# Macaron block on eight cores: the order of every engine's work, the PSUM regions and the split of the elementwise work redone

## What was changed

No operation is added or dropped but 11 more warm-up products (29 for 18). The order of calls on TensorE, ScalarE, VectorE and GpSimd is new, and so are the PSUM region of most uses and the event that frees each, and the lists that give a piece to an engine. `split_low` and `add_bias` now take the engine as an argument. The core of the diff:

```diff
-NORM_BY = ["act", "dve", "dve", "dve", "act", "dve", "dve", "dve", "dve", "act", "dve", "act", "dve", "act", "dve", "dve"]
-NORM_A_BY = ["act", "dve", "dve", "dve", "act", "dve", "act", "act"]
-MIX_LOW_BY = {"k": ["pool", "pool", "pool", "pool", "pool", "pool", "pool", "dve"], "r": ["pool", "pool", "pool", "pool", "pool", "pool", "dve", "dve"]}
-ACT_LOW_BY = ["dve", "dve", "pool", "pool", "dve", "pool", "pool", "dve"]
-ADD_BY = ["dve", "dve", "pool", "pool", "pool", "dve", "pool", "pool", "pool", "pool", "dve", "pool", "dve", "pool", "dve", "dve", "dve"]
-HEADS_HIGH_BY = ["dve", "dve", "act", "dve"]
+NORM_BY = ["dve", "act", "act", "dve", "act", "act", "act", "act", "dve", "act", "act", "dve", "act", "act", "dve", "act"]
+NORM_A_BY = ["dve", "dve", "act", "dve", "dve", "dve", "act", "act"]
+MIX_LOW_BY = {"k": ["dve", "pool", "dve", "pool", "pool", "pool", "dve", "dve"], "r": ["pool", "pool", "pool", "pool", "pool", "pool", "pool", "dve"]}
+ACT_LOW_BY = ["dve", "dve", "dve", "dve", "dve", "dve", "dve", "dve"]
+ADD_BY = ["dve", "dve", "pool", "pool", "pool", "dve", "dve", "pool", "dve", "dve", "dve", "dve", "dve", "pool", "dve", "dve", "dve"]
+BIAS_BY = ["pool", "pool", "pool", "pool"]
+HEADS_HIGH_BY = ["act", "dve", "act", "dve"]
...
-            ("turn_f", 0): (ps_a, None), ("turn_f", 1): (ps_c, None), ("turn_f", 2): (ps_b, gated.at(0)),
-            ("turn_f", 3): (ps_a, gate_made.at(1)), ("turn_f", 4): (ps_b, zt_l_made.at(1)),
-            ("turn_f", 5): (ps_a, x2_made.at(1)), ("turn_f", 6): (ps_c, zt_l_made.at(3)),
...
+            ("turn_f", 0): (ps_a, None), ("k", 0): (ps_b, None), ("turn_f", 1): (ps_a, mixed["r"].at(0)),
+            ("r", 0): (ps_c, None), ("v", 0): (ps_b, relu_made.at(0)), ("k", 1): (ps_c, gate_made.at(0)),
+            ("r", 1): (ps_a, mixed["r"].at(1)), ("turn_f", 2): (ps_b, gated.at(0)),
+            ("v", 1): (ps_c, relu_made.at(1)), ("turn_a", 0): (ps_a, gate_made.at(1)),
+            ("k", 2): (ps_b, mixed["r"].at(2)), ("r", 2): (ps_a, zt_l_made.at(0)),
+            ("turn_f", 3): (ps_b, relu_made.at(2)), ("heads", 0): (ps_c, gated.at(1)),
...
+            ("v", 5): (ps_c, gate_made.at(5)), ("turn_f", 7): (ps_b, mixed["r"].at(6)),
+            ("k", 6): (ps_a, gated.at(4)), ("k", 7): (ps_c, gated.at(5)), ("r", 6): (ps_a, relu_made.at(6)),
+            ("v", 6): (ps_b, mixed["r"].at(7)), ("r", 7): (ps_a, gate_made.at(6)), ("v", 7): (ps_c, relu_made.at(7)),
...
+        def split_low(eng, w):
+            eng.wait_ge(*w_high_made[w].at(0))
+            eng.tensor_tensor(WL[w][:, :, :], raw[w][:, :, :], WH[w][:, :, :].bitcast(F32),
+                              ALU.subtract).then_inc(w_low_made[w].sem, 1)
+
+        def add_bias(eng, b):
+
+            eng.wait_ge(*bo_in_done.at(0))
+            for h in range(2):
+                eng.wait_ge(*shared_at(za_made, NORM_A_BY, 2 * b + h))
+            eng.tensor_tensor(res[b][:, :, :], res[b][:, :, :], bo_all[:, :].unsqueeze(1).to_broadcast([P, T, C]),
+                              ALU.add).then_inc(bias_added[BIAS_BY[b]].sem, 1)
 
...
-            warm(18)
+            warm(29)
             pe.wait_ge(constants_in.sem, 16)
-            turn_f(0, 0); turn_f(0, 1); warm(8); k_high(0, 0); k_high(0, 1); turn_f(1, 0); turn_f(1, 1); k_low(0)
+            turn_f(0, 0); turn_f(0, 1); warm(8); k_high(0, 0); k_high(0, 1); k_low(0); turn_f(1, 0); turn_f(1, 1)
...
-            k_high(7, 1); k_low(7); r_high(7, 0); v_low(6, 0); v_low(6, 1); r_high(7, 1); r_low(7); v_high(7, 0)
-            v_high(7, 1); v_low(7, 0); v_low(7, 1)
+            k_high(1, 1); k_low(1); r_high(1, 0); turn_f(2, 0); turn_f(2, 1); r_high(1, 1); r_low(1); v_high(1, 0)
+            gram(0); v_low(1, 0); turn_a(0); turn_corner(0); v_high(1, 1); v_low(1, 1); gram_wk(0); k_high(2, 0)
+            scores(0); k_high(2, 1); k_low(2); sum_scores(0); r_high(2, 0); r_high(2, 1); spread_attention(0)
...
+            r_high(5, 1); v_high(4, 0); r_low(5); v_high(4, 1); v_low(4, 0); v_low(4, 1); v_high(5, 0); v_low(5, 0)
+            v_high(5, 1); v_low(5, 1); turn_f(7, 0); turn_f(7, 1); k_high(6, 0); k_high(6, 1); k_low(6)
+            k_high(7, 0); k_high(7, 1); k_low(7); r_high(6, 0); r_high(6, 1); r_low(6); v_high(6, 0); v_high(6, 1)
+            v_low(6, 0); v_low(6, 1); r_high(7, 0); r_high(7, 1); r_low(7); v_high(7, 0); v_low(7, 0); v_high(7, 1)
+            v_low(7, 1)
...
-            split_high("fk"); normalize_f(0, 0); split_high("fv"); split_high("fr"); scale(0, "k", 0); scale(0, "k", 1)
-            split_high("k"); mix_high(0, "k", 0); mix_high(0, "k", 1); scale(0, "r", 0); scale(0, "r", 1); split_high("o")
-            mix_high(0, "r", 0); scale(1, "k", 0); mix_high(0, "r", 1); scale(1, "k", 1); relu(0); scale(1, "r", 0)
-            square_high(0); square(0); mix_high(1, "k", 0); scale(1, "r", 1); mix_high(1, "k", 1); make_gate(0)
...
+            split_high("fk"); normalize_f(0, 1); scale(0, "k", 0); scale(0, "k", 1); split_high("fr")
+            mix_high(0, "k", 0); mix_high(0, "k", 1); split_high("fv"); scale(0, "r", 0); scale(0, "r", 1)
+            normalize_f(1, 0); mix_high(0, "r", 0); mix_high(0, "r", 1); relu(0); scale(1, "k", 0); scale(1, "k", 1)
+            square_high(0); square(0); mix_high(1, "k", 0); mix_high(1, "k", 1); scale(1, "r", 0); make_gate(0)
+            scale(1, "r", 1); normalize_f(2, 0); mix_high(1, "r", 0); mix_high(1, "r", 1); normalize_f(2, 1)
...
+            mix_high(6, "r", 1); scale(7, "k", 0); scale(7, "k", 1); mix_high(7, "k", 0); mix_high(7, "k", 1)
+            relu(6); scale(7, "r", 0); scale(7, "r", 1); square_high(6); relu(7); square(6); mix_high(7, "r", 0)
+            mix_high(7, "r", 1); square_high(7); make_gate(6); square(7); make_gate(7)
...
-            stats("1", 0, 0); stats("1", 0, 1); one_less_mu(); moments("1", 0); stats("1", 1, 0); split_low("fk")
-            stats("1", 1, 1); normalize_f(0, 1); moments("1", 1); stats("1", 2, 0); split_low("fr"); mix_prev(0, "k", 0)
-            mix_prev(0, "k", 1); normalize_f(1, 0); normalize_f(1, 1); mix_prev(0, "r", 0); mix_prev(0, "r", 1)
-            stats("1", 2, 1); stats("1", 3, 0); mix_prev(1, "k", 0); stats("1", 3, 1); moments("1", 2)
-            mix_prev(1, "r", 0); moments("1", 3); mix_prev(1, "k", 1); act_low(dve, 0); mix_prev(1, "r", 1)
...
-            apply_gate(5, 0); apply_gate(5, 1); mix_prev(7, "r", 0); mix_low(dve, 7, "k"); mix_prev(7, "r", 1)
-            add_ffn(dve, 5, 0); mix_low(dve, 7, "r"); apply_gate(6, 0); add_ffn(dve, 6, 0); apply_gate(6, 1)
-            act_low(dve, 7); apply_gate(7, 0); add_ffn(dve, 7, 0); apply_gate(7, 1); add_ffn(dve, 7, 1); apply_gate(7, 2)
-            add_ffn(dve, 7, 2)
+            stats("1", 0, 0); stats("1", 0, 1); moments("1", 0); one_less_mu(); normalize_f(0, 0); stats("1", 1, 0)
+            stats("1", 1, 1); mix_prev(0, "k", 0); mix_prev(0, "k", 1); moments("1", 1); mix_low(dve, 0, "k")
+            mix_prev(0, "r", 0); mix_prev(0, "r", 1); normalize_f(1, 1); split_low(dve, "fr"); stats("1", 2, 0)
+            stats("1", 2, 1); stats("1", 3, 0); mix_prev(1, "k", 0); moments("1", 2); mix_prev(1, "k", 1)
+            act_low(dve, 0); stats("1", 3, 1); mix_prev(1, "r", 0); apply_gate(0, 0); apply_gate(0, 1)
+            mix_prev(1, "r", 1); add_ffn(dve, 0, 0); add_ffn(dve, 0, 1); stats("a", 0, 0); stats("a", 0, 1)
...
+            mix_prev(6, "r", 1); act_low(dve, 5); apply_gate(4, 0); apply_gate(4, 1); normalize_f(7, 0)
+            apply_gate(5, 0); mix_low(dve, 6, "k"); apply_gate(5, 1); mix_prev(7, "k", 0); mix_prev(7, "k", 1)
+            mix_low(dve, 7, "k"); add_ffn(dve, 4, 0); add_ffn(dve, 4, 1); add_ffn(dve, 5, 0); add_ffn(dve, 5, 1)
+            mix_prev(7, "r", 0); mix_prev(7, "r", 1); act_low(dve, 6); apply_gate(6, 0); mix_low(dve, 7, "r")
+            act_low(dve, 7); apply_gate(6, 1); add_ffn(dve, 6, 0); apply_gate(7, 0); add_ffn(dve, 7, 0)
+            apply_gate(7, 1); apply_gate(7, 2); add_ffn(dve, 7, 1); add_ffn(dve, 7, 2)
 
...
-            root("1", 0); split_low("fv"); root("1", 1); split_low("k"); mix_low(pool, 0, "k"); split_low("o")
-            mix_low(pool, 0, "r"); root("1", 2); root("1", 3); mix_low(pool, 1, "k"); mix_low(pool, 1, "r"); root("a", 0)
-            add_bias(0); add_ffn(pool, 1, 0); add_ffn(pool, 1, 1); mix_low(pool, 2, "k"); root("a", 1)
-            mix_low(pool, 2, "r"); add_bias(1); mix_low(pool, 3, "k"); act_low(pool, 2); mix_low(pool, 3, "r")
-            add_ffn(pool, 2, 0); act_low(pool, 3); root("a", 2); add_bias(2); root("2", 0); add_ffn(pool, 3, 0)
-            add_ffn(pool, 3, 1); root("a", 3); mix_low(pool, 4, "r"); mix_low(pool, 4, "k"); add_bias(3); root("2", 1)
-            add_ffn(pool, 4, 0); mix_low(pool, 5, "k"); add_ffn(pool, 4, 1); mix_low(pool, 5, "r"); root("2", 2)
-            mix_low(pool, 6, "k"); root("2", 3); act_low(pool, 5); add_ffn(pool, 5, 1); act_low(pool, 6)
-            add_ffn(pool, 6, 1)
```

(96 more changed lines are left out.)

41 lines of the change are left out of this document (3 added, 38 removed).

## What the kernel has to compute

```python
# x: (32, 512, 256) float32, weights 256 x 256
def layernorm(x): return (x - mean(x)) / sqrt(var(x) + 1e-5)
def ffn(x, W_r, W_k, W_v, mu_r, mu_k):
    x_prev = x shifted by one token, zeros first
    xr = mu_r * x + (1 - mu_r) * x_prev
    xk = mu_k * x + (1 - mu_k) * x_prev
    return sigmoid(xr @ W_r.T) * (square(relu(xk @ W_k.T)) @ W_v.T)
def attn(x, Wq, Wk, Wv, Wo, bo):          # 16 heads of 16
    q, k, v = x @ Wq, x @ Wk, x @ Wv
    energy = einsum('nahd,nbhd->nab', q, k)
    out = softmax(energy / 4) applied to v, per sequence a 16 x 16 attention
    return out @ Wo + bo
x = x + 0.5 * ffn(layernorm(x)); x = x + attn(layernorm(x)); x = x + 0.5 * ffn(layernorm(x))
```

## Where the time went without the edit

| | value |
|---|---|
| time, median of 3 runs | 170.79 us (169.37 to 170.91) |
| span of the profiled execution, slowest core | 169.8 us (cores 164.7 to 169.8) |
| TensorE busy with products | 145.7 us, 86%, 1016 |
| VectorE busy | 137.0 us, 81%, 289 |
| ScalarE busy | 97.6 us, 57%, 162 |
| GpSimd busy | 85.5 us, 50%, 62 |
| warm-up products on `blank` | 9.4 us of TensorE's time |
| TensorE waits for the first z_f | 4.1 us |

### One profiled run, no edit

One profiled execution on the slowest core, in us unless ns is written; L12 is line 12 of the kernel. 1 busy time (PEld: TensorE's weight loads), 2 busy tenths in 40 slices (PEclk: granted clock), 3 DMA queues, 4 the chain that ended last, 5 costly groups with the idle time before them and its releaser, 6 DMA issues.

```text
span 169.8 us, 3560 instructions; the slowest of 8 cores (164.7 to 169.8 us)
## 1 busy us (share of the span) xinstructions
PE 145.7 (86%) x1016; PEld 133.9 (79%) x1016; DVE 137.0 (81%) x289; ACT 97.6 (57%) x162; POOL 85.5 (50%) x62
## 2 busy tenths in 40 slices
...
DMA packets 5825, 6.52 MB, mean 38 GB/s; under 512 B 560, under 2 KB 4912, under 8 KB 5808
## 3 DMA queue, kind: packets, MB, share of 16 engines
...
## 4 chain that ended last, share of the span: by engine, by line
PE 56%; DVE 18%; issue 11%; DMA 6%; ACT 3%; POOL 1%; SPq 1%; DVEq 0%; ACTq 0%; POOLq 0%
PE ps_d L382 6%; DMA w_fv<-in_f_wv 6%; PE ps_b L312 6%; PE ps_d L326 6%; PE ps_a L312 5%; PE ps_b L320 5%; PE ps_c L312 5%; PE ps_c L320 4%; PE ps_a L320 4%; DVE spread L752 4%; PE ps_b L446 3%; DVE z_f L676 3%; DVE z_a L676 2%; PE ps_b L289 2%; DVE gate L710 2%
## 5 line engine op out<-in xcount | busy, mean ns | idle before, releaser
L256 POOL TENSOR_TENSOR res<-res,gate 128x512 f32<-128x512 f32 x9 | 13.2, 1471 | 18.3 <-DVE gate L710 18.3
L834 POOL TENSOR_TENSOR rstd<-var,minus_half 128x4 f32<-128x4 f32 x8 | 8.5, 1067 | 26.6 <-DVE var L672 26.6
L676 DVE TENSOR_SCALAR z_f<-res,neg_mean,rstd 128x256 f32<-128x256 f32 x22 | 17.9, 861 | 0.8 <-POOL rstd L834 0.7
L663 DVE BATCH_NORM_STATS2 stats<-res 128x6 f32<-128x256 f32 x32 | 11.8, 414 | 5.7 <-DMA res<-in_x 5.0
L843 POOL TENSOR_TENSOR res<-res,bo_all 128x1024 f32<-128x1024 f32 x4 | 9.9, 2484 | 7.2 <-DVE z_a L676 4.6
L231 POOL TENSOR_TENSOR mix0k_l<-mix0k,mix0k_h 128x1024 fp32r<-128x1024 f32 x4 | 9.6, 2410 | 7.1 <-ACT mix0k_h L543 7.1
L382 PE MATMUL ps_d<-z_a 128*128 128x256 f32 (+1 forms) x64 | 11.2, 328 | 0.1
L289 PE MATMUL ps_a<-constants,z_f 128*128 128x128 f32 x32 | 6.5, 317 | 5.5 <-ACT z_f L507 4.1
L238 POOL TENSOR_TENSOR act_l<-act_k,act_h 128x1024 fp32r<-128x1024 f32 x4 | 11.2, 2792 | 0.0
L382 PEld LDWEIGHTS ps_d<-z_a 128*128 128x128 f32 x64 | 10.0, 191 | 1.1 <-issue 0.3
L570 ACT ACTIVATE gate<-ps_a 128x1024 f32<-128x1024 f32 x5 | 5.1, 1027 | 9.8 <-PE ps_a L320 9.8
...
## 6 DMA issues: line engine op xcount, KB each, us to landing
...
```

Of the source, the lines that this page charges most:

```text
L256: eng.tensor_tensor(stream, stream, gate[q % 2][:, part, :], ALU.add).then_inc(added[ADD_BY[2 * q + h]].sem, 1)
L663: dve.bn_stats(stats_of[n, b][:, t, :], res[b][:, t, :]).then_inc(stat[n].sem, 1)
L676: dve.tensor_scalar(z[:, t, :], res[b][:, t, :], neg_mean[n, b][:, t:t + 1], rstd[n, b][:, t:t + 1], ALU.add, ALU.mult).then_inc(made.sem, 1)
L834: pool.tensor_tensor(rstd[n, b][:, :], var[n, b][:, :], minus_half[:, :], ALU.pow).then_inc(rstd_made[n].sem, 1)
```

## A guess before measuring

TensorE was taken as the bound from 50 to 150 us, the start as hanging on VectorE and what is queued ahead. 1 + 0.5 + 2 + 1 is 4.5 us, plus about 0.5 us: 165.8 us, between 161 and 171.5.

## Measured

Run time went down by 10.0%.

The kernel after took 153.07 us (median, 152.63 to 153.28) against 170.85 us of before in the same series (169.37 to 171.55). The ratio is 0.900, with a 95% interval of 0.896 to 0.904: 17.8 us less. The forecast was 165.8 us.

The account below looks back on a forecast made before the run.

Parts of the forecast that it names:

- I estimate VectorE's total as unchanged: VectorE's whole busy time: 11 us of new work against 8.6 us of z tiles given away, predicted to stay unchanged.
- 2 us for its chain links: VectorE's links in the chain of waits in the first 50 us, predicted to be 2 us shorter.
- About 0.5 us of middle stalls: Stalls in the middle of the kernel, predicted to give about 0.5 us on top of the other terms.
- 3.5 us in all: The start: 1 us for rounding w_fv later, 0.5 us for the warm-up, 2 us for VectorE's chain links.
- TensorE is the bound in the middle: Between 50 and 150 us: TensorE was said to be the bound, idle for little there.
- The term for the clock: The start: eleven more warm-up products fill TensorE's wait for the first z_f, clock granted earlier, about 0.5 us.
- The term for w_fv: The start: ScalarE rounds w_fv later, not before scaling for pass 0, so its 9.84 us load matters less; about 1 us.
- The end: Last V product finishes its first half before the second, so one gate and its addition go under TensorE: about 1 us.
- The strongest way to the other side: PSUM regions rotate afresh: a gate or zt_l 1 us late at some six places costs 6 us, giving 172 us.

## Afterwards

### Why the prediction was wrong

The direction was right, the size was not: 5 us less was forecast, 17.8 us less measured, 170.85 to 153.07 us.

**The main cause.** The new call orders and the new lists of who does what keep TensorE supplied only together, and neither does it alone. With the new lists in the old orders the kernel took 170.85 us, with the new orders and the old lists 179.47 us, with both 153.07 us. TensorE's idle time fell from 24.1 to 9.9 us, and its busy time by 4.1 us. In the new orders the ten z tiles that went from VectorE to ScalarE are the largest part: with those (and one copy) back, and nothing else changed, the kernel took 169.64 us, 16.6 us more. With GpSimd's eleven pieces of mix_l, act_l and additions back it took 161.89 us, 8.8 us more. The two add up to 25.4 of the 26.4 us that the new orders lose with all the old lists. (Eight halves of z_f went to ScalarE and two came back, and one half of z_a came: ten tiles in all. Eleven pieces left GpSimd and one came: ten.)

The mechanism is a VectorE instruction (a tile of z_f or z_a, a spread, a copy, a subtraction or addition with both inputs in SBUF) that is due while GpSimd runs an addition or a subtraction and is held until that has ended. It makes TensorE wait, and after the longer waits TensorE's own products ran at a lower granted clock. One such chain in before (timeline; then, for two stretches, length and busy us of PE, PEld, DVE, ACT and POOL, PEclk, DMA share and GB/s):

```profile
31.37 4.68 DVE L676 TENSOR_SCALAR z_f<-res,neg_mean,rstd 128x256 f32<-128x256 f32 x2
33.48 2.43 POOL L231 TENSOR_TENSOR mix1r_l<-mix1r,mix1r_h 128x1024 fp32r<-128x1024 f32 x1
35.97 1.27 DVE L710 SCALAR_TENSOR_TENSOR gate<-gate,ps_b 128x512 f32<-128x512 f32 x2
37.50 0.68 PE L289 MATMUL ps_b<-constants,z_f 128*128 128x128 f32 x4 [2.61 <-DVE gate L710]
...
39.00:41.00 2.00, 2.00 (x12) 2.00 (x11) 1.79 (x9) 0.00 (x0) 0.00 (x0) 0.50 0.00 0
41.00:43.00 2.00, 2.00 (x15) 2.00 (x15) 2.00 (x5) 0.09 (x1) 1.47 (x2) 0.73 0.00 0
```

Two held tiles keep back the gate, the gate frees the PSUM region that the next transposes need, and TensorE waits 2.6 us for it. The kernel's own products, the same 964 in both kernels, took 145.7 - 9.4 = 136.3 us before and 141.6 - 10.2 = 131.4 us after, at a mean granted clock of 0.966 and 1.000.

**The failed step: "I estimate VectorE's total as unchanged", and 2 us for its chain links.** The total fell from 137.0 to 120.9 us. I had priced the ten tiles of z (normalized input) given away at their mean of 861 ns, 8.6 us, and set it against 11 us of new work. But the mean was not the work: z_f took 0.41 us a tile when free and up to 2.5 us when held by a GpSimd instruction, one tile per instruction. The tiles that stayed got shorter too (504 ns), spread, the small 16x128 scaling of the attention's probabilities, fell from 1650 to 274 ns, and the copy heads_t_h from 1440 to 688 ns. In busy time, all z tiles together fell from 22.6 to 8.1 us, 14.5 us for the 8.6 booked; spread fell by 5.5 us and the copy by 2.9 us, where nothing was booked. I saw one held z_f and booked 2 us for the first 50 us; the excess of the mean over the free 0.41 us should have been read as a queue behind GpSimd, wherever it stands in TensorE's way.

The total by itself is not the gain. With GpSimd's instructions cut into quarters in the kernel before, VectorE's busy time fell by 9.3 us and the kernel by about 1 us; with the eleven GpSimd pieces back in after, it was 120.5 us, as in after, and the kernel took 8.8 us more. What counts is which instruction is held when TensorE needs it, and that the order sets as much as the lists. The forecast had no term for the two together.

**"About 0.5 us of middle stalls" was the second miss.** Counted as TensorE's idle time, by the kernel's own milestones (first Gram product, fourth Gram product, last product, end):

| stretch | before | after |
|---|---|---|
| to the first Gram product | 46.39 - 33.87 = 12.5 us | 34.64 - 29.48 = 5.2 us |
| to the fourth | 63.89 - 59.97 = 3.9 us | 59.11 - 58.47 = 0.6 us |
| to the last product | 54.08 - 51.38 = 2.7 us | 54.05 - 53.69 = 0.4 us |
| to the end | 5.44 - 0.46 = 5.0 us | 3.7 us |

Half of the gain in idle time, 7.3 of 14.2 us, is in the start, where I had counted 3.5 us in all, and 5.6 us in the middle, where I had 0.5. The orders differ, so that a stretch does not hold the same products before and after: the first holds 200 and 202, but with the warm-up ones, 52 and 74, taken off, 148 and 128 of the kernel's own. The idle times can be set side by side, the lengths of the stretches less so. "TensorE is the bound in the middle" was taken to mean that nothing was to be had there; 6.6 us of idle time were, and 5.6 us of them went.

**The term for the clock (0.5 us, from the longer warm-up) had the wrong cause.** With the old 18 warm-up products, after took 153.27 us: the longer warm-up is worth nothing there. In before it is worth 0.9 us (169.96 us). The clock did matter elsewhere, and for more than 0.5 us: in before the granted clock was 0.50 (1.2 GHz) from 39 to 41 us and 0.73 in the two us behind, after TensorE had waited for 2.6 us for a gate; after has neither such a wait nor such a stretch. Part of the 4.9 us by which the kernel's own products got shorter is this, hence a gain of the shorter waits and not of the warm-up. How the 4.9 us divide was not measured.

**The term for w_fv (1 us, because ScalarE no longer rounds this weight ahead of the first scaling) was not tested alone.** The trace fits it: the chain that ended last went through the 9.84 us load of w_fv before, it goes through a 6.43 us load of the input after, and the first k product starts at 16.13 us, not 17.98.

**The end held, and gave a little more than its 1 us:** from the last product to the end the kernel took 5.4 us before and 3.7 us after.

**The strongest way to the other side, a PSUM region freed 1 us late at some six places, did not come to pass.** The fresh rotation of the regions made no wait that shows: from the first k product on TensorE waits for nothing longer than 0.4 us. With the old lists these same orders and regions took 179.47 us, 8.6 us more than before, but not by this mechanism: TensorE's longest waits there were for data, 4.2 us for score_part, 5.8 us for z_f on VectorE, 2.5 us for heads_t_l and 2.1 us for mix0k_l, and one wait for a region was 1.0 us.

**What stays open.** Why the old orders gain nothing from a freer VectorE is narrowed, not settled. With the new lists the old orders still held a copy and a spread in the chain, for 2.94 and 2.12 us. With each long GpSimd instruction cut into quarters much of the holding was gone (VectorE 127.7 us) and the old kernel still took 169.75 us. With the new start alone it took 168.98 us: pass 0's V product ended 4.7 us earlier, and 1.7 us of that were lost by the first Gram product. So the old orders seem to have waits of their own behind those of VectorE. Which engine's order makes them was not tried. Nor were other places for the calls that were moved back: in these kernels each stands where it stood in time on its old engine, and some of the 16.6, 8.8 and 26.4 us may be the price of that place.
